# A two-dimensional spectral convolution on one core: rounds written out, and three PSUM banks in turn in the fill and the drain

### What does this kernel compute?

```python
f1 = jnp.einsum('bchw,wk->bchk', x, H)
f2 = jnp.einsum('bchw,hk->bckw', f1, H)
f3 = v[:, None, None, :, :] * f2[None]
f4 = jnp.einsum('poc,pbchw->pbohw', W, f3)
f5 = jnp.sign(f4) * jnp.maximum(jnp.abs(f4) - T[:, None, None, :, :], 0.0)
f6 = f5.sum(axis=0)
f7 = jnp.einsum('bchw,wk->bchk', f6, H) / n
f8 = jnp.einsum('bchw,hk->bckw', f7, H) / n
return f8 + x
```

### What does the change do?

The loop on the engines is gone: a plain Python loop writes out all 512 rounds and the tail, so that every count and index is a constant. In the fill, step 1 writes banks 0, 6 and 7 in turn and waits for the lo part of three groups back; eight of its 16 groups come ahead of the turning of the weights, instead of one, and ScalarE and VectorE follow that order. In the drain, step 4 takes banks 6, 0, 2 and step 5 takes banks 7, 1, 3 in turn, each waiting for the reader of three groups back. The order of the rounds on every engine stays.

```diff
-        def rounds(eng, one_round):
-            for n in range(2 * G):
-                one_round(n // G, n // G, n % G)
-            with eng.Fori(1, PAIRS - 1) as it:
-                for n in range(2 * G):
-                    one_round(it * 2 + n // G, n // G, n % G)
-            for n in range(2 * G):
-                one_round(B - 2 + n // G, n // G, n % G)
-            for n in range(TAIL):
-                one_round(B + n // G, n // G, n % G)
+    ALL = B * G
...
+        S1_FILL = (S1, S4, S5)
+        S4_DRAIN, S5_DRAIN = (S4, S1, 2), (S5, S2, 3)
+        DRAIN_4, DRAIN_5 = ALL - G + 2, ALL - G + 1
+        CONSTS_AT = G // 2
...
+        def bank_1(n):
+            return S1_FILL[n % 3] if n < G else S1
+        def bank_4(n):
+            return S4_DRAIN[(n - DRAIN_4) % 3] if n >= DRAIN_4 else S4
+        def bank_5(n):
+            return S5_DRAIN[(n - DRAIN_5) % 3] if n >= DRAIN_5 else S5
...
             # TensorE
-                wait_count(pe, f1lo_ready, G * b + g)
+                wait_count(pe, f1lo_ready, n - 2 if n < G else n)
...
-                wait_count(pe, f7lo_ready, G * b + g)
+                wait_count(pe, f7lo_ready, n - 2 if n > DRAIN_4 else n)
...
-                wait_count(pe, y_ready, G * b + g)
+                wait_count(pe, y_ready, n - 2 if n > DRAIN_5 else n)
...
             pe.wait_ge(h32_in, 16)
-            step1(0, 0, 0)
+            for n in range(CONSTS_AT):
+                step1(n)
             pe.wait_ge(consts_in, 16 * (2 + CA))
             pe.wait_ge(w_in, 16 * P)
...
-            for g in range(1, G):
-                step1(0, 0, g)
+            for n in range(CONSTS_AT, G):
+                step1(n)
...
             # VectorE, order of a round (unchanged)
+            for n in range(ALL + TAIL):
+                if n + AT_1 - 1 < ALL:
+                    f1_lo(n + AT_1 - 1)
+                if 0 <= n + AT_5 - 1 < ALL:
+                    residual(n + AT_5 - 1)
+                if 0 <= n - 1 < ALL:
+                    add_high(n - 1, 1)
+                if 0 <= n + AT_4 - 1 < ALL:
+                    f7_lo(n + AT_4 - 1)
...
```

More of the change, by code:

```diff
@@ L29, in spectral_conv_kernel @@
     FR = 4
-    PAIRS = B // 2
-    assert PO == BANK and RPG == 2 and C == HALF * L and B % 2 == 0 and B >= 6 and G == 16
+    assert PO == BANK and RPG == 2 and C == HALF * L and B >= 4 and G == 16
     W_SCALE = 16.0
@@ L122, in spectral_conv_kernel @@
         block = ctx.enter_context(nc.Block())
[L124 to L130, removed]
         def wait_count(eng, semaphore, value):
[L134 removed]
+            if value > 0:
                 eng.wait_ge(semaphore, value)
[L137 to L146 removed]
+        def bank_1(n):
+            return S1_FILL[n % 3] if n < G else S1
@@ L160, in store_y, with chunk @@
[L160 to L173, removed]
+            def chunk(n):
+                b, g = divmod(n, G)
+                return b, g // CPC, slice(g * TPB, (g + CPC) * TPB)
@@ new lines, in load_xin, with load_xy, store_y @@
+            def load_xin(n):
+                b, k, q = chunk(n)
+                wait_count(sp, step1_done, n + CPC - CPC * XS)
+                sp.dma_start(xin[:, k % XS, :, :], x_v[b, :, q, :]).then_inc(xin_in[k % XS], 16)
+            def load_xy(n):
+                b, k, q = chunk(n)
+                wait_count(sp, y_out[k % XS], 16 * (NCH // XS * b + k // XS))
+                sp.dma_start(xy[:, k % XS, :, :], x_v[b, :, q, :]).then_inc(xy_in[k % XS], 16)
+            def store_y(n):
+                b, k, q = chunk(n)
+                sp.wait_ge(y_ready, n + CPC)
+                sp.dma_start(out_v[b, :, q, :], xy[:, k % XS, :, :]).then_inc(y_out[k % XS], 16)
@@ L175, in _ @@
             sp.dma_start(h32[:], h_outer).then_inc(h32_in, 16)
-            for k in range(XS):
-                load_xin(0, k)
+            for n in range(0, CPC * XS, CPC):
+                load_xin(n)
             sp.dma_start(ident[:], eye).then_inc(consts_in, 16)
@@ L185, in _ @@
                 sp.dma_start(w_nat[:, p, :, :], w_v[:, p, :, :]).then_inc(w_in, 16)
[L186 to L204, removed]
+            for n in range(CPC * XS, G + CPC * (XS - 1), CPC):
+                load_xin(n)
+            for n in range(0, ALL + TAIL, CPC):
+                ahead = n + AT_1 + CPC * XS - 3
+                if ahead < ALL:
+                    load_xin(ahead)
+                if 0 <= n + AT_5 - 1 - CPC < ALL:
+                    store_y(n + AT_5 - 1 - CPC)
+                if 0 <= n + AT_5 - 1 + CPC * (XS - 2) < ALL:
+                    load_xy(n + AT_5 - 1 + CPC * (XS - 2))
             for k in range(XS):
@@ L209, in _, with step1 @@
         def _(pe):
-            def step1(b, s, g):
+            def step1(n):
+                b, g = divmod(n, G)
                 k = g // CPC
@@ L213, in step1, with step2 @@
                     pe.wait_ge(xin_in[k % XS], 16 * (NCH // XS * b + k // XS + 1))
-                wait_count(pe, f1lo_ready, G * b + g)
+                wait_count(pe, f1lo_ready, n - 2 if n < G else n)
                 for t in range(TPB):
-                    mm = nc.tensor.matmul(ps[:, S1, t * L:(t + 1) * L], xin[:, k % XS, g % CPC * TPB + t, :], h32[:],
-                                          start=True, stop=True)
+                    mm = nc.tensor.matmul(ps[:, bank_1(n), t * L:(t + 1) * L],
+                                          xin[:, k % XS, g % CPC * TPB + t, :], h32[:], start=True, stop=True)
                 mm.then_inc(step1_done, 1)
-            def step2(b, s, g):
+            def step2(n):
+                b, g = divmod(n, G)
                 if g == 0:
-                    pe.wait_ge(f1lo_ready, G * (b + 1))
-                wait_count(pe, f2lo_ready, G * b + g)
+                    pe.wait_ge(f1lo_ready, n + G)
+                wait_count(pe, f2lo_ready, n)
                 for t in range(TPB):
@@ L228, in step2, with step3 @@
                             ps[:, S2, t * L:(t + 1) * L],
-                            part[:, s, r, half * CB // 2:(half + 1) * CB // 2, :].rearrange("p b a -> p (b a)"),
+                            part[:, b % 2, r, half * CB // 2:(half + 1) * CB // 2, :].rearrange("p b a -> p (b a)"),
                             h128h[:], start=(part is f1hi), stop=(part is f1lo))
                 mm.then_inc(step2_done, 1)
-            def step3(b, g, k):
-                r = g * RPG + k
+            def step3(n, k):
+                r = n * RPG + k
@@ L235, in step3 @@
                 bank = ps[:, S3[r % 4], :]
-                wait_count(pe, low_ready, R * b + r - 3)
+                wait_count(pe, low_ready, r - 3)
                 if k == 0:
-                    pe.wait_ge(f2lo_ready, G * b + g + 1)
+                    pe.wait_ge(f2lo_ready, n + 1)
                 for half in range(HALF):
-                    nc.tensor.matmul(bank, f2hi[:, g % 2, k, half, :], wTlo[:, half, :], start=(half == 0), stop=False)
-                    nc.tensor.matmul(bank, f2hi[:, g % 2, k, half, :], wThi[:, half, :], start=False, stop=False)
+                    nc.tensor.matmul(bank, f2hi[:, n % 2, k, half, :], wTlo[:, half, :], start=(half == 0), stop=False)
+                    nc.tensor.matmul(bank, f2hi[:, n % 2, k, half, :], wThi[:, half, :], start=False, stop=False)
@@ L242, in step3, with step4 @@
                 for half in range(HALF):
-                    mm = nc.tensor.matmul(bank, f2lo[:, g % 2, k, half, :], wThi[:, half, :],
+                    mm = nc.tensor.matmul(bank, f2lo[:, n % 2, k, half, :], wThi[:, half, :],
                                           start=False, stop=(half == HALF - 1))
                 mm.then_inc(step3_done, 1)
-            def step4(b, s, g):
+            def step4(n):
+                b, g = divmod(n, G)
                 if g == 0:
-                    pe.wait_ge(f6lo_ready, G * (b + 1))
-                wait_count(pe, f7lo_ready, G * b + g)
+                    pe.wait_ge(f6lo_ready, n + G)
+                wait_count(pe, f7lo_ready, n - 2 if n > DRAIN_4 else n)
@@ L251, in step4 @@
                 for t in range(TPB):
                     for part in (f6hi, f6lo):
-                        mm = nc.tensor.matmul(ps[:, S4, t * L:(t + 1) * L],
-                                              part[:, s, g * TPB + t, :, :].rearrange("i r o -> i (r o)"), h128h[:],
-                                              start=(part is f6hi), stop=(part is f6lo))
+                        mm = nc.tensor.matmul(ps[:, bank_4(n), t * L:(t + 1) * L],
+                                              part[:, b % 2, g * TPB + t, :, :].rearrange("i r o -> i (r o)"),
+                                              h128h[:], start=(part is f6hi), stop=(part is f6lo))
@@ L256, in step4, with step5 @@
                 mm.then_inc(step4_done, 1)
-            def step5(b, s, g):
-                pe.wait_ge(f7lo_ready, G * b + g + 1)
-                wait_count(pe, y_ready, G * b + g)
```

(251 more changed lines are left out.)

15 lines of the change are left out of this document (removed).

### Where does the old version spend its time?

How to read it: one execution, slowest core, us unless ns; L and a number is a source line. 1 busy time by engine, 2 the same in 40 slices (tenths; PEclk the granted TensorE clock), 3 DMA queues, 4 the chain that set the end, 5 groups by cost and what they waited for, 6 DMA issues and landing times.

```text
span 2684.5 us, 60603 instructions
## 1 busy us (share of the span) xinstructions
PE 2560.0 (95%) x19465; PEld 1670.9 (62%) x19465; DVE 2212.5 (82%) x4098; ACT 2166.9 (81%) x4614; POOL 1526.2 (57%) x1540
## 2 busy tenths in 40 slices
PE   5999999999999999999999999999999999999985
PEld 4566666666666666666666666666666666666642
DVE  1688878888887888888888887888888888788883
ACT  1888878888887888888888887887888888788881
POOL 0566656656565665656656565665656656566660
PEclk6999999999999999999999999999999999999995
DMA  4245555555555555555555555555555555555445
GB/s 117 69 118 166 165 143 166 166 150 161 157 162 149 162 162 154 165 147 162 165 150 164 158 160 146 162 162 153 165 144 165 166 150 160 148 163 161 133 116 143
DMA packets 800389, 407.90 MB, mean 152 GB/s; under 512 B 12464, under 2 KB 800048, under 8 KB 800048
## 3 DMA queue, kind: packets, MB, share of 16 engines
q1 hardware_dynamic: 800048, 403.56, 53.0%
HBM read 269.29 MB, written 134.22 MB: 150 GB/s over the span
## 4 chain that ended last, share of the span: by engine, by line
PE 92%; DVE 2%; issue 2%; ACT 2%; SPq 0%; DMA 0%; ACTq 0%
PE ps L216 18%; PE ps L240 16%; PE ps L243 16%; PE ps L241 16%; PE ps L253 9%; PE ps L227 8%; PE ps L262 4%; PE ps L261 4%; DVE f7lo L398 1%; DVE over L387 1%; ACT over L323 1%; ACT under L325 1%; ACT ps L322 1%; DVE f1lo L373 0%; DVE f2lo L380 0%
## 5 line engine op out<-in xcount | busy, mean ns | idle before, releaser
L451 POOL TENSOR_TENSOR f<-over,under 128x512 f32<-128x512 f32 x512 | 650.1, 1270 | 1057.7 <-DVE over L393 1057.7
L240 PE MATMUL ps<-wTlo,f2hi 128*128 128x512 f16 x2048 | 780.5, 381 | 50.4 <-issue 48.2
L241 PE MATMUL ps<-wThi,f2hi 128*128 128x512 f16 x2048 | 781.1, 381 | 0.0
L322 ACT ACTIVATE ps<-ps,vt 128x256 f32<-128x256 f32 x1024 | 458.9, 448 | 399.0 <-PE ps L243 348.7
L387 DVE SCALAR_TENSOR_TENSOR over<-ps,vt,over 128x256 f32<-128x256 f32 x1024 | 495.3, 484 | 300.6 <-ACT under L325 300.5
L463 POOL TENSOR_TENSOR f6lo<-f,f6hi 128x512 f16<-128x512 f32 x512 | 592.4, 1157 | 41.4 <-POOL f L451 2.2
L243 PE MATMUL ps<-wThi,f2lo 128*128 128x512 f16 x2048 | 615.2, 382 | 0.0
L216 PE MATMUL ps<-h,xin 128*128 128x128 f32 x4096 | 590.1, 289 | 25.8 <-DVE f1lo L373 20.2
L325 ACT ACTIVATE under<-ps,neg_vt 128x256 f32<-128x256 f32 x1024 | 577.1, 564 | 0.0
L323 ACT ACTIVATE over<-ps,neg_vt,vt 128x256 f32<-128x256 f32 x1024 | 570.5, 557 | 0.0
L216 PEld LDWEIGHTS ps<-h,xin 128*128 128x128 f32 x4096 | 517.6, 198 | 29.6 <-issue 17.9
(11 more groups left out here) (28 smaller groups left out, 2804.5 us busy)
## 6 DMA issues: line engine op xcount, KB each, us to landing
xin<-in_x_dram SPq DMA_DIRECT2D x256, 512.0 KB, 3.7
xy<-in_x_dram SPq DMA_DIRECT2D x256, 512.0 KB, 4.9
out_dram<-xy SPq DMA_DIRECT2D x256, 512.0 KB, 3.5
w_nat<-in_W_dram SPq DMA_DIRECT2D x2, 256.0 KB, 3.0
h<-in_h_outer_dram SPq DMA_DIRECT2D x1, 64.0 KB, 1.8
ident<-in_eye_dram SPq DMA_DIRECT2D x1, 64.0 KB, 5.3
h<-in_h_inner_dram SPq DMA_DIRECT2D x1, 64.0 KB, 3.8
h32q<-in_h_outer_dram SPq DMA_DIRECT2D x4, 16.0 KB, 2.9
```

Of the source, the lines that this page charges most:

```text
L240: nc.tensor.matmul(bank, f2hi[:, g % 2, k, half, :], wTlo[:, half, :], start=(half == 0), stop=False)
L241: nc.tensor.matmul(bank, f2hi[:, g % 2, k, half, :], wThi[:, half, :], start=False, stop=False)
L322: nc.scalar.activation(bank[:, 0:C], bank[:, 0:C], ACT.Copy, scale=vt[:, 0, 0, r:r + 1])
L451: nc.gpsimd.tensor_tensor(f6[:, g % 2, :, :].rearrange("i k o -> i (k o)"), over[:, g % FR, :, :].rearrange("i k o -> i (k o)"), under[:, ...
```

### How long did it take before?

| what | value |
|---|---|
| time, median of 3 runs (lowest, highest) | 2685.82 us (2677.88, 2689.57) |
| profiled execution: its time, its span | 2686.3 us, 2684.5 us |
| TensorE busy / VectorE / ScalarE / GpSimd | 95% / 82% / 81% / 57% |
| chain that ended last: TensorE, VectorE, ScalarE, issue | 92%, 2%, 2%, 2% |
| mean granted TensorE clock | 0.969 |
| granted clock, stretches 20 to 40, 40 to 60 us | 0.56, 0.50 |
| granted clock, stretches 2640 to 2660, 2660 to 2680 us | 0.50, 0.50 |
| stretch 525 to 530 us: TensorE busy, clock, DMA | 5.00 of 5 us, 1.00, 92 GB/s |
| stretch 530 to 535 us | 4.91 of 5 us, 1.00, 246 GB/s |
| stretch 535 to 540 us (a turn of the loop) | 1.96 of 5 us, 0.77, 49 GB/s |
| stretch 540 to 545 us | 5.00 of 5 us, 0.89, 72 GB/s |
| instruction queues q8, q14 | 3.11 MB, 1.24 MB |

### What happened to the run time?

Run time went down by 4.8%.

The kernel after takes 2555.85 us (median of 4 runs, 2554.82 to 2557.01), the kernel before beside it 2687.39 us: a ratio of 0.9517, 95% interval 0.9493 to 0.9541.

What follows compares the result with a forecast made beforehand. TensorE was taken to bound the middle, stopped only by the loop's turns, and a chain through one PSUM bank at half clock both ends; 54 + 36 + 15 = 105 us saved gave 2580 us, between 2562 and 2603.

Steps and rivals of the forecast that it cites:

- the price of a turn: Loop's turn: TensorE stands still 3.7 us waiting for issue, plus half a microsecond for the clock drop.
- The estimate of the clock: Around each loop turn: the clock drops (0.77 and 0.89 in the table), costing another half microsecond.
- The term for the turns: Middle of the run: writing out the loop removes 13 x 4.2 = about 54 us.
- The fill: Start: three banks and eight rounds ahead of the weights start step 2 at 30 to 37 us; about 36 us saved.
- The drain: End: step 4 leaves the cycle, a round takes 2.45 instead of 3.27 us; sixteen rounds save 13 us, taken as 15.
- the forecast cycle of step 5, residual and f7lo: Drain: step 5 to residual 1.10 us, residual to f7lo 0.61, f7lo with handover 0.74, together 2.45 us a round.
- The rival: Written-out code: runs out of instructions, 3.7 us every 8 rounds, 237 us more, 2817 us; slower given 0.02.

### Why was the prediction right about the direction and too high by 24 us?

- **The main cause.** 105 us were forecast to go, and 131.5 went. Over half of them came from the 13 turns of the loop. With nothing but the loop written out the kernel took 2613.12 us; in the traces the rounds at the turns give back 74.0 us and all other rounds of the middle stay at 4.86 us. The rest is the fill, 42 us, and the drain, 14.4 us. No run puts the drain's banks back alone; its share is read from the two traces.
- **The step that failed: the price of a turn.** The prediction took 3.7 us of standing still from TensorE's waits (48.2 us in 13) and estimated half a microsecond for the drop of the clock, 4.2 us a turn and 54 us. A turn cost 5.7 us on average (74.0 / 13), so that about 2.0 us and not 0.5 lay behind the stop. In one turn taken apart 3.29 us were the stop and 1.49 us the matmuls behind it, which ran at half clock. The estimate of the clock rested on granted shares of 5 us stretches (0.77 and 0.89), which average idle time at full clock (1.00 from 535 to 537 us) with work at half (0.50 from 538 to 541 us); the durations of the matmuls behind the stop (0.61 against 0.38 us) gave it directly. With the branch's target announced, the one turn behind which the matmuls of step 3 kept the full clock's duration cost 3.5 us, the other twelve 4.7 to 5.0 us. The term for the turns was 20 us short. That TensorE waited for nothing else up to 2600 us was read a little wrongly too: after 2500 us it waited 5.6 us in 13 waits for f7lo, which belongs to the last image and not to the turns.
- **What a turn waits for.** That all engines stand still together, so that nothing is caught up, was right, and it is sharper than it was put: one engine standing is enough. With TensorE alone out of the loop the kernel still took 2674.92 us against 2694.56 us; with the branch's target announced to all engines at the head of each turn, ScalarE and VectorE no longer stopped, TensorE did, and the time was 0.9987 of before; with TensorE written out and the target announced to the other four it was 2613.53 us, as with no loop at all (2613.12 us). So the branches and the counts from registers of those four engines cost nothing that the time shows; what ScalarE and VectorE cost was their 49.9 and 51.9 us of waiting for issue at the loop's head, which went together with the packets of q14.
- **What the stops hold.** With the target announced at the head of each turn, the second instruction queue, q14, which doesn't hold TensorE's code (1.24 MB with TensorE in the loop and out of it), moved nothing from 400 to 2300 us, where it had moved 0.95 MB: the loop's code was not fetched earlier, it was not fetched again. TensorE's queue moved 2.33 MB in that time, as before, and each of its 13 stops (3.0 to 3.5 us) holds a packet of 16 KB; TensorE went on 1.7 to 1.9 us after it had landed. That points to a fetch as what TensorE waits for too; what fills the time behind the landing, and why the announcement didn't help TensorE, is not shown. The traces point the same way for ScalarE and VectorE: their 49.9 and 51.9 us of waiting went to nothing once the target was announced, together with the packets of q14.
- **The fill.** Three banks were forecast to make step 2 start between 30 and 37 us; it started at 27.10 us, 41.5 us earlier than before instead of 36. The mechanism was right: with one bank put back it started at 59.55 us and the kernel took 2589.21 us. Only the size was off, by 5.5 us: in the second eight rounds a round cost 0.93 us where 1.13 (the duration of one round's matmuls, tail included) or 2.07 at half clock had been taken, because TensorE now works without gaps there and its matmuls last 0.28 us, as at the full clock, from the third round on; in the first two they last 0.42. One more microsecond came behind the fill, since the first step 3 began at full clock: its round took 4.20 us instead of 5.30.
- **The drain.** 15 us were forecast, 14.4 came, but the closeness is luck: two errors cancel. The banks in turn begin only with the third group of the last image, so 13 rounds and not 16 became shorter; and nine of these ran at full clock, 1.99 instead of 3.27 us, where 2.45 us had been taken for all, with 2 us on top in case the clock rose. At half clock the forecast cycle of step 5, residual and f7lo was right (2.41 to 2.42 us).
- **The rival**, that written-out code runs out of instructions as a turn does and ends at 2817 us, did not happen: from 100 to 2440 us TensorE waited 1.3 us in all, none of it for issue. A stop every 8 rounds was the author's supposition; no run shows one.

### What carries over to other kernels?

Price a loop's turn by the rounds at it, start to start against a normal round, not by the wait that the profile shows: the work behind the stop at a lower clock belongs to it (here 3.29 + 1.49 us). Taking the turn from the busiest engine alone bought little here, where the engines hand work to each other each round; it had to go from all of them, by writing out or by announcing the branch where that helps (TensorE alone written out gave 20 us; with the branch announced to the other four besides, 81 us). Three PSUM banks in turn in place of one that is awaited each round can be worth more than the wait too: in the fill TensorE no longer paused 1.40 to 1.49 us a round, and its matmuls took 0.93 us a round at the full clock instead of 2.05 to 2.08 us.

### What was not expected of the hardware?

- The announced branch target took the stop away on ScalarE and VectorE (49.9 and 51.9 us over 13 turns), with nothing more moved by q14 from 400 to 2300 us (0.95 MB before), and left TensorE's (42.0 us over 13 turns, put down to VectorE by the profile).
- The price of the turns and the spread between runs changed from chip to chip and run to run: the kernel before ran from 2675.0 to 2701.08 us over all its runs on the two chips of the experiments, while the two kernels whose engines don't stop at turns and have the old fill and drain (all written out; TensorE written out with the others announced) ran from 2611.95 to 2613.8 us. So the turns were worth 66 us on the one chip and 81 on the other. The turns of the other engines alone brought little spread: with TensorE alone written out the runs went from 2673.68 to 2675.96 us.
- At the very start of these executions the durations told the clock, not the granted share. In the fill with one bank put back the share is printed as 1.00 from 10 to 30 us while a round's matmuls last 2.05 to 2.08 us, as they do from 50 to 60 us, where it is 0.50: the trace's rows of the clock begin only at 34.56 us there (at 18.84 us in the kernel before, at 9.04 us in the kernel after), and the view takes 1.00 ahead of them.
